# Attention chunks turned only by way of DRAM, with the mask made on ScalarE

### What does this kernel compute?

```python
S = adj + eye(n)
h = x @ W
scores = where(S > 0, h @ U @ h.T, -inf)
att = softmax(scores, axis=-1) * (S > 0)
y = (S * att) @ h
out = layernorm(x + y)
```

### Which lines change?

TensorE turns no chunk; all 256 are turned in blocks by VectorE, stored to DRAM and loaded back, with four landing buffers where there was one and eight DRAM slots where there were four. The scores are made 2^-90 times as large (M is scaled), the mask is made on ScalarE as relu(1 - 2^126 adj), and VectorE scales back by 2^90 as it subtracts the mask. VectorE weights chunks 0, 1 and 5 of each tile, GpSimd the other five, and GpSimd makes all low parts. The last normalization goes from VectorE to ScalarE. Value matmuls lag the scores by 14 steps for every chunk (10 and 14 before).

```diff
-    BY_PE, BY_DMA = 0, 1
-    PE_AV, DMA_FLIP, DMA_PARTS, DMA_AV = 10, 8, 12, 14
+    Z = 8
+    RAWS = 4
+    PARTS, AV = 13, 14
+    DVE_WEIGHTS = (0, 1, 5)
+    POOL_WEIGHTS = (2, 3, 4, 6, 7)
...
 SyncE
+            def bounce_out(k, a):
+                sp.wait_ge(flipped, BODY * k + a + 1)
+                sp.dma_start(z_dram[a % Z, :, :], adj[:, a, :]).then_inc(z_out[a % Z], 16)
+            def bounce_in(k, a, row_sent=None):
...
+                    if not is_static(k) or BODY * k + a >= RAWS:
+                        sp.wait_ge(flipped_lo, BODY * k + a - RAWS + 1)
+                    sp.wait_ge(z_out[a % Z], 16 * (2 * k + 1) if a < Z else 32 * (k + 1))
                 for b in range(Q):
...
+                    sp.dma_start(flip_raw[b * B:(b + 1) * B, a % RAWS, :].rearrange("k (a e) -> k a e", a=Q),
                                  z_dram[...].rearrange("(a k) (b e) -> b k a e", a=Q, b=Q)[b])\
+                        .then_inc(z_back[a % RAWS], 16)
+            def body(k):
+                for a in range(BODY):
...
+                    bounce_out(k, a)
...
+                        bounce_in(k, a - 1, ...)
...
+                    if a % 2 == 0 and (...):
+                        adj_load(PPB * k + PPB + a // 2 - 1, (a // 2 - 1) % PPB)
 GpSimd
+                if live(k, s, PARTS):
+                    a = (s - PARTS) % BODY
+                    pool.wait_ge(flipped_hi, BODY * k + s - PARTS + 1)
+                    nc.gpsimd.tensor_tensor(by_run(flip[:, a % 2, LO, :]), raw_runs(a % RAWS),
+                                            by_run(flip[:, a % 2, HI, :]).bitcast(F32),
                                             ALU.subtract).then_inc(flipped_lo, 1)
+                for back in released(s):
+                    if (s - back) % NC in POOL_WEIGHTS and live(k, s, back):
+                        weight(k, s, back)
 ScalarE
+            def mask(k, s, ahead):
...
+                nc.scalar.activation(bias[:, a % 2, :], adj[:, a, :], ACT.Relu, bias=one[:, :], scale=-STEEP)\
+                    .then_inc(bias_ready, 1)
+            def rounded(k, s):
+                t, a = BODY * k + s - PARTS, (s - PARTS) % BODY
+                act.wait_ge(z_back[a % RAWS], 16 * Q * (BODY // RAWS * k + (s - PARTS) // RAWS + 1))
+                if not is_static(k) or t >= 2:
+                    act.wait_ge(av_done, t - 1)
+                nc.scalar.activation(by_run(flip[:, a % 2, HI, :]), raw_runs(a % RAWS), ACT.Copy)\
+                    .then_inc(flipped_hi, 1)
...
+                    exponential(k, s, 8)
...
+                    rounded(k, s)
...
+                    exponential(k, s, 7)
...
+                    mask(k, s, 1)
 VectorE
+                if a % NC in DVE_WEIGHTS:
+                    dve.wait_ge(exp_done, t + 1)
+                    nc.vector.tensor_tensor(pm[:, slot(a), :], pm[:, slot(a), :], adj[:, a, :], ALU.mult)\
+                        .then_inc(weighted_dve, 1)
...
+                nc.vector.transpose(adj[:, a, :].rearrange("p (b g r) -> p g b r", b=Q, g=Q),
+                                    pm[:, slot(a), :].rearrange("p (g b r) -> p g b r", b=Q, g=Q)).then_inc(flipped, 1)
 TensorE
-                    for i in range(CH // P):
-                        last = nc.tensor.transpose(turnP[:, i * P:(i + 1) * P],
-                                                   pm[:, slot(a), i * P:(i + 1) * P], ident[:, :])
-                    last.then_inc(turn_done, 1)
...
+                if live(k, s, AV):
...
+                    pe.wait_ge(flipped_lo, BODY * k + s - AV + 1)
...
+                    values(accP[a // NC], c, flip[:, a % 2, :, :]).then_inc(av_done, 1)
```

More of the change, by code:

```diff
@@ L40 @@
 BIG = 1e30
+SMALL = 2.0 ** -90
+STEEP = 2.0 ** 126
 def is_static(v):
@@ L299, in stream @@
                     act.wait_ge(m_done, 1)
-                    copy(M[:, :, HI, :], mP).then_inc(m_hi, 1)
+                    nc.scalar.activation(M[:, :, HI, :], mP, ACT.Copy, scale=SMALL).then_inc(m_hi, 1)
             def sums(layer, e, f):
@@ L450, in stream @@
                     dve.wait_ge(m_hi, 1)
-                    low(M[:, :, LO, :], mP, M[:, :, HI, :]).then_inc(m_lo, 1)
+                    nc.vector.scalar_tensor_tensor(out=M[:, :, LO, :], in0=mP, scalar=SMALL,
+                                                   in1=M[:, :, HI, :].bitcast(F32), op0=ALU.mult,
+                                                   op1=ALU.subtract).then_inc(m_lo, 1)
             def sums(layer, e, f):
@@ L724, in attention @@
     LAST = NT * NC
-    PAIRS = LAST // 2
     PPB = BODY // 2
@@ L728, in attention @@
     B = P // Q
-    Z = 4
-    BY_PE, BY_DMA = 0, 1
-    PE_AV, DMA_FLIP, DMA_PARTS, DMA_AV = 10, 8, 12, 14
+    Z = 8
[3 more added lines that the diff above has]
+    POOL_WEIGHTS = (2, 3, 4, 6, 7)
     with ExitStack() as ctx:
@@ L745, in attention @@
         bias = sb("bias", [P, 2, CH], BF16)
-        turned = sb("turned", [P, 2, CH], F32R)
         flip = sb("flip_parts", [P, 2, 2, CH], F32R)
-        flip_raw = sb("flip_raw", [P, CH], F32)
+        flip_raw = sb("flip_raw", [P, RAWS, CH], F32)
         q = sb("q", [P, FT, 2, 2 * P], F32R)
@@ L752, in attention @@
         rsum, rinv = sb("rsum", [P, 2, 1], F32), sb("rinv", [P, 2, 1], F32)
-        tick = sb("tick_att", [P, 1], F32)
+        tick, one = sb("tick_att", [P, 1], F32), sb("one", [P, 1], F32)
         rows = sb("rows_att", [P, 2, D], F32)
@@ L756, in attention @@
         veps, rstd = sb("veps_att", [P, 2, 1], F32), sb("rstd_att", [P, 2, 1], F32)
+        nmean = sb("nmean_att", [P, 2, 1], F32)
         scoreP = [ps(f"scoreP{i}") for i in range(4)]
-        turnP = ps("turn_att")
         accP = [ps("accP0"), ps("accP1")]
@@ L766, in attention @@
         z_out = [sem(f"z_out{i}") for i in range(Z)]
-        z_back = sem("z_back")
+        z_back = [sem(f"z_back{i}") for i in range(RAWS)]
+        one_ready = sem("one_ready")
         xt_hi, xt_lo = sem("xt_hi"), sem("xt_lo")
@@ L772, in attention, with walk @@
                                                        ("scores_done", "masked", "mrow_ready", "nmax_ready"))
[L773 to L778, removed]
+        exp_done, flipped = sem("exp_done"), sem("flipped")
+        weighted_pool, weighted_dve = sem("weighted_pool"), sem("weighted_dve")
+        flipped_hi, av_done = sem("flipped_hi"), sem("av_done")
+        flipped_lo = sem("flipped_lo")
+        half_ready, rsum_ready, rinv_ready = (sem(n) for n in ("half_ready", "rsum_ready", "rinv_ready"))
         y_ready, stats_ready, mv_ready = sem("y_att_ready"), sem("stats_att_ready"), sem("mv_att_ready")
         veps_ready, rstd_ready, fin_ready = sem("veps_att_ready"), sem("rstd_att_ready"), sem("fin_ready")
+        nmean_ready, centred = sem("nmean_att_ready"), sem("centred")
         def slot(a):
-            return NC if a == 2 * NC - 1 else a % NC
-        def walk(eng, step, tail=BODY + 4):
+            return NC if a == NC else a % NC
+        def walk(eng, step, tail=BODY + NC):
             for s in range(2 * BODY):
@@ L798, in live, with raw_runs @@
             return not is_static(k) or 0 <= BODY * k + s - back < LAST
[L800 to L806, removed]
         def by_run(part):
             return part.rearrange("p (g a r) -> p a g r", a=Q, g=Q)
-        def raw_runs():
-            return flip_raw[:, :].rearrange("p (a g r) -> p a g r", a=Q, g=Q)
+        def raw_runs(b):
+            return flip_raw[:, b, :].rearrange("p (a g r) -> p a g r", a=Q, g=Q)
         def of_tile(k, s, behind):
@@ L819, in of_tile, with released, rank @@
             return not is_static(k) or 0 <= n < NT
+        def released(s):
+            return {0: (8, 7), NC - 1: ()}.get(s % NC, (7,))
+        def rank(k, a, chunks):
+            return len(chunks) * (2 * k + a // NC) + chunks.index(a % NC)
         block = ctx.enter_context(nc.Block())
@@ L849, in store @@
                     .then_inc(out_sent[s], 16)
[L851 to L862, removed]
-                for b in range(Q):
[L864 to L887, removed]
+            def bounce_out(k, a):
+                sp.wait_ge(flipped, BODY * k + a + 1)
+                sp.dma_start(z_dram[a % Z, :, :], adj[:, a, :]).then_inc(z_out[a % Z], 16)
+            def bounce_in(k, a, row_sent=None):
+                if a < 0:
+                    sp.wait_ge(z_out[a % Z], 32 * k)
+                    sp.wait_ge(flipped_lo, 4 * (4 * k - 1))
+                else:
+                    if not is_static(k) or BODY * k + a >= RAWS:
+                        sp.wait_ge(flipped_lo, BODY * k + a - RAWS + 1)
+                    sp.wait_ge(z_out[a % Z], 16 * (2 * k + 1) if a < Z else 32 * (k + 1))
+                for b in range(Q):
+                    if row_sent is not None and b == Q - 1:
+                        sp.wait_ge(out_sent[row_sent[0]], 16 * row_sent[1])
+                    sp.dma_start(flip_raw[b * B:(b + 1) * B, a % RAWS, :].rearrange("k (a e) -> k a e", a=Q),
```

(193 more changed lines are left out.)

### Where does the old version spend its time?

One profiled execution on the slowest core, in us unless ns is written; L12 is line 12 of the kernel. 1 busy time (PEld: TensorE's weight loads), 2 busy tenths in 40 slices (PEclk: granted clock), 3 DMA queues, 4 the chain that ended last, 5 costly groups with the idle time before them and its releaser, 6 DMA issues. The chain is left out here.

```text
span 1684.7 us, 28448 instructions
## 1 busy us (share of the span) xinstructions
PE 1641.5 (97%) x8272; PEld 1374.1 (82%) x8272; DVE 1037.7 (62%) x2484; ACT 746.7 (44%) x1462; POOL 557.3 (33%) x489
## 2 busy tenths in 40 slices
PE   8999999999999999999889999999999999999995
PEld 6888888888888888888768788888888888888874
DVE  5555445455566665666666766666766676666773
ACT  5555444455544444444434444443444344444432
POOL 0000000000000000000126566666676676666664
PEclk9999999999999999999999999999999999999998
DMA  8555555556555565565545555555555555555542
GB/s 298 208 206 192 183 192 178 179 204 212 193 179 200 209 202 196 173 214 197 179 178 157 176 179 176 179 182 174 181 178 184 175 174 181 187 179 174 178 158 85
DMA packets 173565, 312.82 MB, mean 186 GB/s; under 512 B 19281, under 2 KB 101201, under 8 KB 173521
## 3 DMA queue, kind: packets, MB, share of 16 engines
q1 hardware_dynamic: 166608, 299.70, 53.2%
q10 hardware_dynamic: 6912, 12.59, 2.0%
HBM read 261.88 MB, written 50.33 MB: 185 GB/s over the span
## 5 line engine op out<-in xcount | busy, mean ns | idle before, releaser
L423 DVE TENSOR_TENSOR adj_parts<-adj_raw,adj_parts 128x512 fp32r<-128x512 f32 x512 | 349.9, 692 | 303.6 <-ACT adj_parts L275 303.0
L275 ACT ACTIVATE adj_parts<-adj_raw 128x512 fp32r<-128x512 f32 x512 | 320.8, 632 | 388.2 <-PE aggP L561 379.2
L916 POOL TENSOR_TENSOR pm<-pm,adj 128x512 f32<-128x512 f32 x256 | 339.5, 1344 | 66.8 <-ACT pm L975 59.8
L252 POOL TENSOR_TENSOR rstd<-veps,neg_half 128x1 f32<-128x1 f32 x32 | 18.0, 564 | 801.9 <-DVE veps L506 801.9
L1067 DVE CUSTOM_DVE_ANT_0 pm<-scoreP,bias 128x512 f32<-128x512 f32 x256 | 176.3, 689 | 166.1 <-PE scoreP L1109 166.1
L982 ACT ACTIVATE turned<-turn_att 128x512 fp32r<-128x512 f32 x128 | 76.8, 600 | 386.6 <-PE turn_att L1151 386.6
L922 POOL TENSOR_TENSOR flip_parts<-flip_raw,flip_parts 128x512 fp32r<-128x512 f32 x128 | 167.0, 1305 | 212.9 <-ACT flip_parts L989 209.8
L975 ACT ACTIVATE pm<-pm,nmax 128x512 f32<-128x512 f32 x256 | 182.1, 715 | 82.0 <-DVE nmax L1076 82.0
L559 PE MATMUL aggP<-adj_parts,node_x 128*128 128x512 f32 x512 | 201.2, 393 | 7.6 <-DVE adj_parts L423 7.6
L1124 PE MATMUL accP<-node_x,flip_parts 128*128 128x512 f32 x512 | 198.3, 421 | 6.4 <-POOL flip_parts L922 6.4
L1107 PE MATMUL scoreP<-node_h,q 128*128 128x512 f32 x512 | 202.6, 396 | 1.2 <-DVE q L999 1.2
(11 more groups left out here) (138 smaller groups left out, 2679.0 us busy)
## 6 DMA issues: line engine op xcount, KB each, us to landing
adj_raw<-adjT SPq DMA_DIRECT2D x256, 512.0 KB, 3.3
adj<-adjN SPq DMA_DIRECT2D x128, 512.0 KB, 3.7
zd<-adj SPq DMA_DIRECT2D x128, 256.0 KB, 2.2
flip_raw<-zd SPq DMA_DIRECT2D x512, 64.0 KB, 2.0
src_raw<-xT SPq DMA_DIRECT2D x8, 512.0 KB, 5.1
h1T<-outT ACTq DMA_DIRECT2D x8, 512.0 KB, 3.5
src_raw<-h1T SPq DMA_DIRECT2D x8, 512.0 KB, 5.2
rows<-x_rows SPq DMA_DIRECT2D x32, 128.0 KB, 3.9
```

Source lines behind the costliest of these rows:

```text
L275: return nc.scalar.activation(out, value, ACT.Copy)
L423: return nc.vector.tensor_tensor(out, value, high.bitcast(F32), ALU.subtract)
L916: nc.gpsimd.tensor_tensor(pm[:, slot(a), :], pm[:, slot(a), :], adj[:, a, :], ALU.mult)\
```

### How fast was the old version?

| | before |
|---|---|
| median time | 1686.74 us |
| the profiled execution, its span | 1686.53 us, 1684.7 us |
| busy: PE, DVE, ACT, POOL | 97%, 62%, 44%, 33% |
| mean granted TensorE clock | 0.993 |
| DMA queue q1 (SyncE's) | 299.70 MB, 53.2% of 16 engines' span |
| L1019 DVE mask (bias) | 256 x 535 ns |
| L1067 DVE mask added, maximum | 256 x 689 ns |
| L975 ACT exponential | 256 x 715 ns |
| L916 POOL weights | 256 x 1344 ns |
| L922 POOL low part of bounced chunks | 128 x 1305 ns |
| flip_raw<-zd, issue to landing | 512 DMAs of 64 KB, 2.0 us |

### Faster or slower?

Slower: a run takes 5.2% more time than it did.

The changed kernel takes 1771.58 us (median, 1770.97 to 1777.7, 4 runs) against 1685.14 us for the kernel before. The ratio, taken over all runs and not from the two medians, is 1.0521, with a 95% interval of 1.0493 to 1.055. It is 86 us slower; 1641 us was forecast.

The account below looks back on a forecast made before the run. The prediction took TensorE to bound attention: 1686.7 us less 56 for transposes, plus 5 for returning waits and 5 for the deeper lag, gives about 1641 us, with a range of 1624 to 1692 us.

Parts of the forecast that it names:

- TensorE bounds attention, and the transposes are worth 56 us: Attention: TensorE busy 99.96 of 100 us; dropping 128 groups of four transposes, 0.44 us each, saves 56 us.
- SyncE needs 2.4 us a chunk and fits into 2.9: Attention: five bounce DMAs at 0.43 us and half an adj load per chunk, within a step of about 2.9 us.
- GpSimd 2.1 us, ScalarE about 2.0, VectorE below 1.9: Attention: time each of these engines needs per chunk after the change, all fitting the step of about 2.9 us.
- The DMA engines are the tightest, at 0.85 to 0.9: Attention: DMA share rises from 0.56 to an estimated 0.85 to 0.9 with 0.5 MB more per chunk pair, still fitting.
- The strongest way to a slower kernel: Attention: doubled bounce traffic on one queue delays rounding and TensorE; 3.2 us a chunk, about 1715 us; chance of slower 0.18.
- Two part buffers for each chunk give back 5 us: Attention: two part buffers serve each chunk instead of each pair, so some waits return, taken as 5 us.
- the deeper lag another 5: Start and end of attention: the deeper lag costs a few microseconds more, entered in the sum as 5 us.

### Why was the prediction wrong?

The main cause: SyncE, which issues all of attention's DMAs one after the other, had to stand in each pair of chunks until a store to DRAM had landed, and that store was queued right behind a load of `adj` of 512 KB. In a stretch of 600 us it stood 113 us for such stores. With the reads of a stored chunk issued one iteration later, and the adj load moved along with them, the same transfers and the same compute took 1637.8 us where the change took 1771.6 us and the kernel before 1685.2 us. With only the adj load moved from ahead of the store to behind it, the kernel took 1657.0 us.

- *TensorE bounds attention, and the transposes are worth 56 us.* Right, a little high. With three of each four transposes left out of the kernel before it took 1648.6 us against 1685.2 us, from which 50 to 52 us are estimated for all.
- *SyncE needs 2.4 us a chunk and fits into 2.9.* This is the step that failed, in two ways. It added up issues and left out the wait between them: in the trace of the changed kernel SyncE waits 113 us of 600 for its own stores, 0.66 us for each chunk. Such a wait could be read before the change: 94 us of 600 in the old kernel, for the one store in two chunks. It was harmless there, as TensorE was busy for 599 of the 600 us and SyncE had 192 us more in which it stood for GpSimd. And the issues were sized too low: four loads take 1.73 to 1.93 us, each gap between issues another 0.1 to 0.2 us, so a pair takes 5.4 us (6.78 less 1.4 of waiting), 2.7 a chunk, before the stores and loads of rows. With the wait gone the kernel ran at 2.98 us a chunk and not 2.9, and one more 512-byte DMA for each chunk then cost 83 us: SyncE was a limit even there.
- *GpSimd 2.1 us, ScalarE about 2.0, VectorE below 1.9.* Busy for 376, 355 and 346 of 600 us with 170 chunks, they took 2.2, 2.1 and 2.0 us a chunk: a little more than forecast, and all well within the step.
- *The DMA engines are the tightest, at 0.85 to 0.9.* They were not what slowed the kernel. The changed kernel left them at 0.80; with the wait gone they went to 0.95 with 276 GB/s against 232. So the forecast share was too low for a step of about 2.9 us, and whether they could carry much more stays open. The Trainium skill, "DMA: Bandwidth & Descriptors", Specifications, gives about 358 GB/s of HBM bandwidth for a core; no stretch of 600 us here comes near it.
- *The strongest way to a slower kernel: the doubled traffic on one queue stretches landings until each step waits, 1715 us.* Half right, with too low a chance (0.18) and too small a size: 3.53 us a chunk and not 3.2. Landings did stretch, and ScalarE's rounding and TensorE did wait. But it was taken for a matter of traffic, where it was one of order: with the same traffic and stores that landed no sooner the wait was gone. What set the pace was SyncE standing for its own stores, and that sentence has no such wait.
- *Two part buffers for each chunk give back 5 us, the deeper lag another 5.* No run took these alone. ScalarE's rounding waited 208 us of 600 for the DMA and 10 us for TensorE to free a part buffer, so the buffers had little part in the loss. The sum of 1641 us is near the 1637.8 us of the kernel with the reads moved. That is partly luck: TensorE was busy for 98% there, as the sum assumes, but SyncE, which the sum took to have 0.5 us to spare, had next to none.

### What carries over to other kernels?

When work moves from a compute engine to the DMA queue, write down one period of the issuing engine as a timeline, with issues, gaps and each wait for a landing; a sum of issue times and a share of DMA bandwidth miss the wait. Between a transfer and the wait for it put other issues, at least one more period of them, and where the wait can't be moved, put no large transfer right ahead of it in the same queue. The list of SyncE's waits in the kernel before shows already for which landings it stands, here 94 us of 600, even where nothing is lost by it yet. The Trainium skill, "DMA: Bandwidth & Descriptors", Rules for kernel authors, advises to issue a DMA early and wait on its semaphore late, to overlap it with compute. Here it was overlapped with SyncE's other issues, and the gain was 134 us of 1772.

### What did the runs show of the hardware that was not expected?

- A DMA of 512 bytes for each of 256 chunks cost the kernel 0.32 us each where SyncE had no time to spare (83 us in all), and 0.03 us each where it fell into a wait (9 us in all, with two runs 8 us apart).
- The Trainium skill, "DMA: Bandwidth & Descriptors", Issuing engines are not separate DMA queues, calls the time to initiate a DMA usually small beside the DMA. So it is here, 0.43 us for a 64 KB load that lands after 2.4 us or more (medians); but one engine issued all of them, and with the wait gone these issues were a limit of the kernel.
- The mask took 708 ns as an activation on ScalarE and 535 ns on VectorE before. VectorE's weights, a product of two 128x512 float32 tiles, took 809 ns in attention, where its subtraction of the same shape takes 692 ns in the first layer. Neither engine was near its limit (355 and 346 us busy of 600). From the page after, the mask; from the groups of 1200 to 1300 us, the weights; from the page before, the subtraction of the first layer:

```profile
L981 ACT ACTIVATE bias<-adj,one 128x512 bf16<-128x512 f32 x256 | 181.3, 708 | 7.5 <-DVE mx L1081 4.6
```

```profile
L1058 DVE TENSOR_TENSOR pm<-pm,adj 128x512 f32<-128x512 f32 x11 | 8.9, 809 | 0.0
```

```profile
L423 DVE TENSOR_TENSOR adj_parts<-adj_raw,adj_parts 128x512 fp32r<-128x512 f32 x512 | 349.9, 692 | 303.6 <-ACT adj_parts L275 303.0
```
